# Another order of all five engines in an AdaLN attention and expert block on 8 cores

### Which function is being tuned?

```python
h = _layernorm(x) * (1 + ca) + sa
q, k, v = split_heads(h @ Wq + bq), split_heads(h @ Wk + bk), split_heads(h @ Wv + bv)
att = softmax(where(causal, q @ k.T / sqrt(8), -inf)); y = (att @ v) @ Wo + bo
x = x + ga * (layernorm(y) * gamma + beta)
h = _layernorm(x) * (1 + cb) + sb
routed = sum_e coef[t, e] * (silu(h @ gate_e) * (h @ up_e)) @ down_e    # coef: softmax, the two largest kept
shared = (silu(h @ shared_gate) * (h @ shared_up)) @ shared_down
x = x + gb * (routed + shared)
```

### Which lines change?

No step is added, taken away or given other operands; only the order in each engine's list is another. The core of the diff, cut to the parts that differ most:

```diff
@@ ORDER "pe"
-    "pe": ("warm.14 mods.0 xt warm.3 k q k0 q0 mods.1 gates s1.0 s1.1 s1.2 s1.3 k1 s1.4 s1.5 q1 s1.6 s1.7 max.0.0 v s1.8"
-           " s1.9 s1.10 fill.3.2 s1.11 s1.12 s1.13 fill.3.3 s1.14 fill.3.1 max.0.1 s1.15 s1.16 s1.17 s2.0 s2.1 fill.3.0"
-           " s1.18 s1.19 s2.2 max.1.0 s1.20 s1.21 s1.22 pv.0 s1.23 s1.24 s1.25 s2.3 s2.4 pv.1 s1.26 s2.5 max.1.1 s1.27 s2.6"
+    "pe": ("warm.14 mods.0 xt warm.3 k q k0 q0 k1 mods.1 gates s1.0 s1.1 s1.2 s1.3 s1.4 q1 s1.5 s1.6 s1.7 max.0.0 v s1.8"
+           " s1.9 s1.10 s1.11 fill.3.0 s1.12 s1.13 fill.3.1 s1.14 s1.15 max.0.1 s2.0 s2.1 s1.16 s1.17 s1.18 max.1.0"
+           " fill.3.3 s1.19 s1.20 s1.21 s2.2 s1.22 s1.23 s2.3 s2.4 fill.3.2 s2.5 s1.24 s1.25 s2.6 max.1.1 s1.26 s2.7 pv.0"
...
-           " s2.36 s2.37 s2.38 pv.20 pv.21 s2.39 x2t.0 pv.22 pv.23 gu.0.0 o.1.1 gu.0.1 lg.0 ot.1 y.1 gu.0.2 down.0.0 ct.0"
-           " gu.0.3 coef.0.0 gu.0.4 x2t.1 down.0.1 coef.0.1 down.0.2 lg.1 gu.1.0 gu.1.1 down.0.3 gu.1.2 down.0.4 gu.1.3"
-           " gu.1.4 ct.1 down.1.0 coef.1.0 coef.1.1 down.1.1 down.1.2 down.1.3 down.1.4"),
+           " pv.18 pv.19 s2.36 s2.37 s2.38 pv.20 s2.39 pv.21 x2t.0 pv.22 pv.23 lg.0 o.1.1 gu.0.0 ot.1 gu.0.1 y.1 gu.0.2"
+           " ct.0 down.0.0 coef.0.0 gu.0.3 x2t.1 gu.0.4 lg.1 gu.1.0 gu.1.1 gu.1.2 gu.1.3 coef.0.1 down.0.1 gu.1.4 ct.1"
+           " down.0.2 down.0.3 coef.1.0 down.0.4 coef.1.1 down.1.0 down.1.1 down.1.2 down.1.3 down.1.4"),
@@ ORDER "dve"
-    "dve": ("zeros.0 zeros.1 zeros.2 xstat.0 xstat.1 cond xn.0 xn.1 mods.0 h1T.1 zeros.3 rep krest qrest k0 qlow mods.1"
-           " centre s1.0 s1.1 s1.2 s1.3 gates s1.4 s1.5 s1.6 s1.7 s1.8 s1.9 s1.10 s1.11 s1.12 s1.13 s1.14 s1.15 s1.16 s1.17"
+    "dve": ("zeros.0 zeros.1 zeros.2 xstat.0 xstat.1 cond xn.0 xn.1 mods.0 h1T.1 rep zeros.3 centre krest qrest k0 mods.1"
+           " qlow s1.0 s1.1 s1.2 s1.3 s1.4 s1.5 s1.6 s1.7 s1.8 s1.9 s1.10 s1.11 s1.12 s1.13 s1.14 s1.15 s1.16 s1.17 s1.18"
+           " s1.19 s1.20 s1.21 s1.22 s1.23 gates s1.24 s1.25 s1.26 s1.27 s1.28 s1.29 s1.30 s1.31 s1.32 s1.33 s1.34 s1.35"
...
-           " s1.36 s1.37 s1.38 s1.39 s1.40 o.0.0 s1.41 s1.42 s1.43 s1.44 s1.45 o.0.1 o.1.0 x2.0 x2n.0 o.1.1 gu.0.0 route.0"
-           " up.0.0 gu.0.1 rank.0 weights.0 up.0.1 gu.0.2 x2.1 gu.0.3 up.0.2 up.0.3 x2n.1 c.0.0 c.0.1 gu.0.4 up.0.4 c.0.2"
+           " s1.36 s1.37 s1.38 s1.39 s1.40 s1.41 o.0.0 s1.42 s1.43 s1.44 s1.45 o.0.1 o.1.0 x2.0 x2n.0 route.0 o.1.1 gu.0.0"
+           " up.0.0 rank.0 gu.0.1 weights.0 up.0.1 x2.1 gu.0.2 up.0.2 x2n.1 gu.0.3 c.0.0 c.0.1 up.0.3 route.1 gu.0.4 rank.1"
@@ ORDER "act"
-    "act": ("zeros.0 zeros.1 cond zeros.2 zeros.3 h1T.0 khi qhi kmid qmid q0 gates k1 q1 max.0.0 send.0.0 v max.0.1"
-           " send.0.1 s2.0 s2.1 s2.2 max.1.0 s2.3 s2.4 s2.5 max.1.1 s2.6 s2.7 s2.8 max.2.0 s2.9 s2.10 s2.11 s2.12 max.3.0"
+    "act": ("zeros.0 zeros.1 cond h1T.0 khi qhi kmid q0 qmid zeros.2 gates zeros.3 k1 max.0.0 send.0.0 v q1 max.0.1 s2.0"
+           " max.1.0 send.0.1 s2.1 s2.2 s2.3 s2.4 s2.5 s2.6 s2.7 max.1.1 s2.8 s2.9 s2.10 s2.11 s2.12 s2.13 s2.14 max.2.0"
@@ ORDER "sp"
-    "sp": ("stack.0 stack.2 stack.1 stack.3 maxima.1.0 maxima.1.1 maxima.2.0 maxima.3.0 maxima.2.1 maxima.3.1 store.0"
+    "sp": ("stack.0 stack.2 stack.1 maxima.1.0 stack.3 maxima.1.1 maxima.2.0 maxima.3.0 maxima.2.1 maxima.3.1 store.0"
```

### What does the profiler show before the change?

The page is one execution under the profiler, slowest core; times in us unless marked ns, Lnnn a source line. Parts: engine busy times, 40 slices in busy tenths (PEclk is TensorE's granted clock), DMA queues, the critical chain, the costliest instruction groups (busy, mean ns, idle before and its releaser), DMA issues.

```text
span 89.9 us, 1847 instructions; the slowest of 8 cores (88.6 to 89.9 us)
## 1 busy us (share of the span) xinstructions
PE 81.4 (91%) x602; PEld 45.8 (51%) x602; DVE 62.7 (70%) x247; ACT 44.6 (50%) x94; POOL 32.5 (36%) x65
## 2 busy tenths in 40 slices
PE   5998998998997999899999997997998977999870
PEld 1335356343544434554445563553476836897660
DVE  4776699997896578994999922006408699788950
ACT  4993284342002512986697779858553432233200
POOL 6833033479998621036215570332500402000000
PEclk9999999999999999999999999999999999999999
DMA  0979979326777730000000000000000000000202
GB/s 8 238 197 307 318 277 252 75 86 157 97 197 218 191 124 0 0 3 10 6 0 0 10 0 0 3 7 4 0 0 0 0 0 0 7 0 0 58 0 58
DMA packets 3585, 6.54 MB, mean 73 GB/s; under 512 B 344, under 2 KB 2616, under 8 KB 3576
## 3 DMA queue, kind: packets, MB, share of 16 engines
q1 hardware_dynamic: 3402, 6.20, 26.3%
q10 hardware_dynamic: 174, 0.22, 0.8%
HBM read 5.06 MB, written 1.31 MB: 71 GB/s over the span
## 4 chain that ended last, share of the span: by engine, by line
PE 64%; DMA 14%; DVE 11%; ACT 5%; issue 2%; POOL 1%; DVEq 0%; ACTq 0%
PE s_bank L878 12%; PE pv_bank L921 12%; PE s_bank L898 10%; PE s_bank L990 9%; DMA q_stack<-max_rows 9%; PE s_bank L1026 6%; DMA x_in<-x 5%; PE s_bank L837 5%; DVE s_bank L679 3%; PE pv_bank L959 2%; PE misc L936 2%; DVE stats_x L589 2%; PE misc L930 1%; POOL rstd_x L427 1%; DVE mean_var_x L593 1%
## 5 line engine op out<-in xcount | busy, mean ns | idle before, releaser
L679 DVE CUSTOM_DVE_ANT_0 s_bank<-s_bank,causal_row 128x128 f32<-128x128 f32 (+3 forms) x60 | 27.5, 526 | 4.6 <-PE s_bank L878 4.6
L533 ACT ACTIVATE probs<-s_bank 128x512 f32<-128x512 f32 x40 | 22.0, 594 | 11.3 <-PE s_bank L898 11.0
L898 PE MATMUL s_bank<-q_stack,k_stack 128*128 128x256 bf16 (+1 forms) x96 | 13.8, 255 | 1.2 <-DMA q_stack<-max_rows 0.6
L461 POOL TENSOR_SCALAR_AFFINE_SELECT probs<-probs 128x512 f32<-128x512 f32 x15 | 9.4, 635 | 8.2 <-ACT probs L533 8.1
L921 PE MATMUL pv_bank<-probs,v_aug 128*32 128x256 f32 (+1 forms) x192 | 12.3, 352 | 0.0
L990 PE MATMUL s_bank<-h2T,ffn_sb 128*128 128x256 f32 x40 | 10.3, 388 | 1.1 <-DVE probs L759 1.1
L898 PEld LDWEIGHTS s_bank<-q_stack,k_stack 128*128 128x128 bf16 x96 | 7.0, 97 | 7.3 <-issue 4.5
L679 DVE DVE_READ_ACCUMULATOR2_ANT row_max<- 128x1 f32 x64 | 9.1, 142 | 0.0
L990 PEld LDWEIGHTS s_bank<-h2T,ffn_sb 128*128 128x128 f32 x40 | 7.0, 190 | 2.3 <-DVE probs L759 1.4
L574 ACT ACTIVATE tanh_g<-s_bank 128x256 f32<-128x256 f32 x10 | 3.8, 383 | 8.4 <-PE s_bank L990 7.5
L793 PE MATMUL pv_bank<-ones 128*128 128x512 bf16 x17 | 6.7, 571 | 1.0 <-POOL neg_half L465 1.0
(11 more groups left out here) (134 smaller groups left out, 124.6 us busy)
## 6 DMA issues: line engine op xcount, KB each, us to landing
k_stack<-k_scr SPq DMA_DIRECT2D x4, 288.0 KB
q_stack<-q_scr SPq DMA_DIRECT2D x4, 288.0 KB
ffn_sb<-ffn SPq DMA_DIRECT2D x1, 960.0 KB, 10.9
late_sb<-late SPq DMA_DIRECT2D x1, 901.0 KB, 8.4
k_scr<-k_parts SPq DMA_DIRECT2D x2, 256.0 KB, 3.8
q_scr<-q_parts SPq DMA_DIRECT2D x3, 128.0 KB, 3.5
qkv_sb<-qkv SPq DMA_DIRECT2D x1, 320.0 KB, 5.0
x_in<-x SPq DMA_DIRECT2D x2, 128.0 KB, 4.0
```

Source lines behind the costliest of these rows:

```text
L461: nc.gpsimd.affine_select(out=view, in_=view, compare_op=ALU.is_ge, fill=0.0, base=0, pattern=[[0, GH], [1, P]], channel_multiplier=-1).th ...
L533: nc.scalar.activation(probs[:, 512 * n:512 * (n + 1)], s2_bank[n % S2_BANKS][:, :], ACT.Exp, scale=SCALE).then_inc(exp_done, 1)
L679: inst = nc.vector.tensor_tensor_reduce(out=src, in0=src, in1=causal_row[:, T - w:T], scale=1.0, scalar=MASKED, op0=ALU.add, op1=ALU.max, ...
L898: inst = nc.tensor.matmul(dst[:, at:at + P * nq], k_stack[:, hh, P * kt:P * (kt + 1)], q_stack[:, hh, P * qt:P * (qt + nq)], start=not mas ...
```

### What were the times without the change?

| what | before |
|---|---|
| time, median of 3 runs | 92.34 us (92.06 to 93.47) |
| the profiled execution | 91.59 us, span of its slowest core 89.9 us |
| spans of the eight cores | 88.6 to 89.9 us |
| granted TensorE clock, every core | 1.000 |
| TensorE busy | 81.4 us (91% of the span), 602 products |
| VectorE busy | 62.7 us (70%) |
| ScalarE busy | 44.6 us (50%) |
| GpSimd busy | 32.5 us (36%) |
| chain that ended last, by engine | TensorE 64%, DMA 14%, VectorE 11%, ScalarE 5% |

### What was expected?

The prediction took TensorE, busy 81.4 of 89.9 us, as the bound. No gain at the first bf16 product, 0.5 us ahead of gu.0.4 and 0.1 or 0.2 us from gates took 0.6 to 0.7 off 92.34: 91.7 us, range 90.0 to 93.5.

### Faster or slower?

New time over old: 1.0611, so slower.

The new order takes 98.64 us, median of 4 runs (97.31 to 100.68), against 92.20 us before (91.34 to 93.47, 4 runs): a ratio of 1.0611, 95% interval 1.0459 to 1.0763.

The account below looks back on a forecast made before the run.

Parts of the forecast that it names:

- the step that failed: Whole kernel: no product added or removed, TensorE at full granted clock, so only its idle time can change; 2.7 us at most.
- The sum: Gains over all named places: 0.6 to 0.7 us off 92.34 us.
- the maxima would land about 1 us earlier: First bf16 product: earlier landing of the maxima should offset about 0.8 us longer waiting; put at no gain.
- the strongest way to the slower side: First bf16 product and s2.3: maxima still land at 28.4 us, TensorE arrives 0.8 to 1.2 us sooner; about 94.3 us.
- The second half of that rival: At s2.3: the second send, now behind s2.0 and max.1.0 on ScalarE, makes it wait another 1 us.
- the wait of 1.09 us in the expert part: Ahead of gu.0.4, waiting for VectorE's hidden block: half counted as won, 0.5 us.
- VectorE's gates step leaving the stretch: Stretch of the first maxima, where TensorE is busy 9 tenths anyway: a gain of 0.1 or 0.2 us.

### Why was the prediction wrong?

The main cause of the measured 98.64 us: with the new order TensorE's granted clock falls from 2.4 to 1.2 GHz, in the profiled execution mostly between 27 and 46 us and for 3 to 14 us at a time; 23 of 32 core executions have a lowered mean clock (before: 5 of 216), and the slowest core makes the time. One core whose clock was at half for 13.7 us took 94.5 us where another at full clock took 88.5. Where the clock held, the new order takes 89.2 us per core, against 89.0 to 89.3 before: the order as such is worth nothing.

What decides over the clock is where full-row work stands in this stretch, in which most products are of 32 rows, and only the filling products (128 rows by 512 columns, their result read by nothing), the projections and the products on the values are of full rows. Moving three of the four filling steps on the kernel before, and nothing else, made it 100.08 us, and on one core there the clock fell while TensorE was busy 2.50 of 2.50 us with no wait ahead. Adding 24 filling products to the kernel after left 1 of 32 core executions fallen.

Waits in this stretch seem to do it too, though no run changes a wait alone. Of the cores of one execution after, the five that waited 1.00 us or more ahead of the first bf16 product fell within 1.5 us of it, and the three that waited less held. With only the first bf16 products early on the kernel before it was 96.47 us, from 92.03 to 100.47. With the first third of TensorE's list put back on the kernel after, where TensorE then waited 0.9 us for a bank, it was 104.96 us. How the loss divides between the spacing and the waits isn't settled: putting the first bf16 products later on the kernel after took the wait away on six of eight cores and gave 97.07 us, filling it gave 96.83, and neither is clear of the 98.64 us. Two more things stay open. The products of 32 rows are float32 and the filling ones bf16, and no run separates the rows from the number type. And the fall hits some cores and not others of the same execution; why these, no run shows.

Point by point:

- The prediction said that no product is added or removed, so that the order can only win idle time of TensorE or make more of it, and that the clock was full in every stretch shown. This is the step that failed. It took the full clock as given, and the profile held the warning: four steps of products whose result nothing reads stand exactly among the products of 32 rows. Moving three of these steps alone brought the clock down, and the change moves them too. The sum left out a term that came to 1.5 to 9.7 us on the five fallen cores of one execution (spans of 90.7 to 98.9 us against 89.2), and to 6.4 us in the device time.
- It said that TensorE would come to the first bf16 product about 0.8 us sooner, but that the maxima would land about 1 us earlier because the last stack transfer was behind them. TensorE did come sooner: at 26.3 to 26.8 us on seven cores (the eighth had already fallen and came at 31.0), against 27.0 to 27.9 before. The maxima, issued at 20.0 to 20.6 us on these seven, let TensorE go on 7.0 to 8.4 us later on the six of them where it waited, at 27.55 to 28.68 us. Before, they were issued at 19.5 to 20.2 us and took 8.0 and 8.3 us on the two cores that waited (to 27.74 and 28.45 us); on the other six they were there when TensorE came, at 27.0 to 27.7 us. The last stack transfer left at 24 to 25 us before and at 31 us or later after. The earlier landing isn't there. So seven of eight cores waited 0.7 to 2.1 us, where two of eight had waited, 0.16 and 0.56 us.
- It named this wait as the strongest way to the slower side, at 94.3 us. The direction was right, and the price was that of the wait alone; the clock was missing from it, and a core that fell once lost up to 6 us. The second half of that rival, a wait of s2.3 for the later second send, doesn't show in the lists of waits.
- It counted 0.5 us for the wait of 1.09 us in the expert part. After, that wait is gone on all cores, and the transposition ahead of it waits 0.77 us for the second normalisation instead: 0.3 us won. That mechanism was right, its size was 0.3 instead of 0.5 us, and it is too small to matter.
- It counted 0.1 to 0.2 us for VectorE's gates step leaving the stretch. Nothing of it shows, and ScalarE's later gates copy made TensorE wait 0.16 or 0.23 us at s1.3 on all eight cores.

TensorE's timeline after on core 2, at full clock, for the fourth point:

```profile
72.95 0.49 PE L967 MATMUL misc<-early_sb,x_n 128*128 128x128 f32 x2 [0.77 <-DVE x_n L601]
```

From 5 to 50 us the granted clock is 1.00 or 0.50 in every quarter microsecond except those in which it changes. The Trainium skill says the same in "TensorE: Matmul & The Clock Gate", section "What's actually happening": a gate passes four or eight of eight pulses, depending on how busy TensorE has been. By that rule, if busy is read as instructions in flight, the core that was busy 2.50 of 2.50 us, with the filling steps moved, shouldn't have fallen, and it did; here the measurement decides. The Trainium skill's "Perfetto Trace Analysis", section "Matmul Optimizations", says: "The matmul engine dynamically scales power based on utilization, so it's important that matmuls execute back-to-back in batches." Here back-to-back wasn't enough: the rows of that core show products back to back until the clock fell.

### What carries over to other kernels?

Where a kernel has products that nothing reads, their places belong to the design: before pricing a change of order by idle time, ask what full-row work it leaves among the small products, real products of 128 rows perhaps included. Judge it on all cores and over several executions, because a clock at the edge falls on some cores only (17 of 80 in one run) and a single profile can miss it, as it did there. And don't expect that putting back one engine's order undoes a change: what one list does to the waits of another can be worse than the change itself (104.96 against 98.64 us).

### What did the runs show of the hardware?

- A TensorE busy without a gap isn't safe from a lower clock: with most of the products of 32 rows, it fell at 27.9 us on one core that had been busy 2.50 of 2.50 us right before.
- The same program can fall or hold on neighbouring cores in the same execution, and from one execution to the next: in one execution of the kernel after, three cores at clock 1.000 and five between 0.879 and 0.981.
- In this kernel each microsecond at half clock costs about 0.44 us of the span (6.0 us over 13.7 us, two cores of one execution). Over the five fallen cores of that execution it is an estimated 0.4 to 0.6 us, against 89.0 us, the mean of the three that held.
- A fallen clock came back within the same run: in the profiled execution of the kernel after at 31.3 us on one core, with ten more products of 32 rows right behind, at 46.1 us at the latest, and it was 1.00 on all eight cores from 47 to 85 us.
